# Eight-core transformer decoder on Trainium2: 603 matmuls of a zero block are taken off TensorE

## The chip, the cores and the metric

The kernel runs on all eight cores of one Trainium2 chip as a single program. Each core has a matrix engine (TensorE; PE in the profile, with PEld for its weight loads), VectorE (DVE), ScalarE (ACT), GpSimd (POOL) and a queue engine (SyncE, SP) that issues transfers. Each engine runs its own list of instructions in order, and engines wait for each other by semaphores. The metric is device time in microseconds of the slowest core.

TensorE's clock has two levels here, 1.2 GHz and 2.4 GHz. The profile shows the granted share of full speed: 1.00 is 2.4 GHz, 0.50 is 1.2 GHz.

## The reference

Four decoder layers work on a float32 activation of 4 x 512 tokens x 128 features. Each layer adds three sublayers to it: self-attention, attention to a context of 77 rows, and a feed-forward part. The kinds differ from layer to layer:

```python
x = x + _L0_attn_ref(_layernorm(x, axis=-1), ...)    # 16 heads of 8, ALiBi, causal
x = x + _L0_xattn_ref(_layernorm(x, axis=-1), ctx_1024, ctx_1024, mask, ...)   # relu weights, 16 heads of 8
x = x + _L0_ffn_ref(_layernorm(x, axis=-1), ...)     # 15 routed experts and a shared one
x = x + _L1_attn_ref(_layernorm(x, axis=-1), ...)    # full attention, 16 heads of 8, a small gating network
x = x + _L1_xattn_ref(ctx_1024, _layernorm(x, axis=-1), ...)   # 16 heads of 64, keys: tokens and context
x = x + _L1_ffn_ref(_layernorm(x, axis=-1), ...)     # int8 weights, gated, 384 hidden
x = x + _L2_attn_ref(_layernorm(x, axis=-1), ...)    # two attentions: global latent and window of 32, both with rope
x = x + _L2_xattn_ref(ctx_1024, _layernorm(x, axis=-1), ...)   # 8 heads of 64
x = x + _L2_ffn_ref(_layernorm(x, axis=-1), ...)     # a Fourier product
x = x + _L3_attn_ref(_layernorm(x, axis=-1), ...)    # causal, 16 heads of 64
x = x + _L3_xattn_ref(ctx_1024, ctx_1024, _layernorm(x, axis=-1), mask, ...)   # 16 heads of 8, context only
x = x + _L3_ffn_ref(_layernorm(x, axis=-1), ...)     # 8 experts, top 2, gated
```

## The kernel before, in words

Two cores share one batch entry. Up to layer 3 both compute all 512 tokens (four tiles of 128); from the last self-attention on each computes 256 tokens of its own (two tiles). Thirteen sublayers run one after the other (layer 2's self-attention is two of them), each a block of instruction lists, one list for each engine, with a barrier between blocks.

A sublayer begins with a norm (class Norm): VectorE takes statistics, ScalarE a root, VectorE scales four tiles, TensorE transposes them (line 633), ScalarE copies the result out as `xt`. Then TensorE projects queries, keys and values (`project_tensor`), and VectorE and ScalarE take the results out of PSUM and split them into rounded parts. "Thin" attentions have heads of 8, and a second small product (`spread`, lines 967 to 976) lays four heads out side by side; "wide" ones have heads of 64 and project two heads at a time.

The main loop of an attention is a list of steps that `plan` writes and that all engines follow. A score step (line 1345, mask at 1348) multiplies queries by keys into one of two banks, and VectorE takes the row maxima (line 1448). A guard step transposes the maxima (line 1364) and VectorE puts them into the query operand, so that the exponential can't overflow. An expo step (lines 1386 to 1394) multiplies again the other way round, and ScalarE takes the exponential (line 1535). A value step (line 1410) multiplies by the values, two expo steps later. The scores of the first two units (a unit is one or two heads) are computed ahead of the loop; while the first two units are in the loop, two score steps stand beside each expo step in a thin attention that works on all tiles, later fewer. After the loop `output_tensor` multiplies each tile by the output weights (lines 1548 and 1552) as soon as VectorE has divided it, and VectorE adds it to the activation.

Between these steps the kernel issues products of a constant identity block with a constant block of zeros, 128 x 512 in bf16, by the helper `keep_warm` (line 515). They write into PSUM banks that the next real product overwrites, and nobody waits for them or reads them. They stand: 8 (16 where the norm has two roots) ahead of the norm's transposes, and 2 behind them; 8 at three places of a rope attention; 4 behind the projections of a thin attention; 2 behind each score of the first two units and, in thin attentions, behind each score that is computed while the first two units are in the loop; 8 ahead of the first output tile and 3 ahead of each further one. In all 603 on each core.

Of the kernel before, what the change touches and what calls it, by code (L numbers as in the profile page):

```python
# [385 lines left out]
SCORE_BANK, EXPO_BANK, VALUE_BANK, TURN_BANK, OUT_BANK = 0, 2, 4, 6, 7  # L386
IDLE_BANK = EXPO_BANK

WARM_NORM, WARM_NORM_AGAIN, WARM_FEATURES, WARM_SCORE, WARM_END, WARM_OUT = 8, 8, 2, 2, 8, 3
WARM_ROPE, WARM_OPERANDS = 8, 4  # L390

RAMP = 2
OUT_BANKS = (OUT_BANK, TURN_BANK, SCORE_BANK, SCORE_BANK + 1)
# [13 lines left out]
class Core:  # L407
# [101 lines left out]

        e.activation(self.table_cells[:, cell:cell + 1], self.c("ones")[:, 0:1], function)  # L510

    def keep_warm(self, e, count, bank=IDLE_BANK):

        for _ in range(count):
            e.matmul(self.ps[:, bank, :], self.identity_b[:, :], self.idle[:, :], start=True, stop=True,  # L515
                     skip_group_check=True)

    def spread(self, name):

        at, wide, r = self.spread_at[name]  # L520
# [36 lines left out]
class Norm:  # L557
# [69 lines left out]

    def tensor(self, e):
        co, s = self.sub.core, self.sub.s
        co.keep_warm(e, WARM_NORM + WARM_NORM_AGAIN * (self.roots - 1))  # L630
        for i in range(self.tiles):
            e.wait_ge(s["normed"], i + 1)
            last = e.transpose(co.ps[:, TURN_BANK, i * 128:i * 128 + 128], co.xn[:, i, :], co.c("identity"))
        last.then_inc(s["turned"], 1)
        co.keep_warm(e, WARM_FEATURES)


RINGED = ("parts", "kc", "v", "spread")
# [2 lines left out]
class Attention:  # L641
# [106 lines left out]
    def plan(self):  # L748

        heads = self.heads  # L750

        ev = []

        def score_tiles(u):
            if self.relu or u >= len(self.units):
                return []
            return [(p, t) for p in self.units[u] for t in self.score_steps]

        def expo_tiles(u):
            return [(p, t) for p in self.units[u] for t in self.step_tiles]  # L760

        def value(pt):
            ev.append(("value",) + pt)
            if pt[1] == self.step_tiles[-1] and pt[0] % self.per_group == self.per_group - 1:
                ending.append([FINISH_LAG, pt[0] // self.per_group])

        ahead = 2
        for u in range(ahead):
            for st in score_tiles(u):
                ev += [("score",) + st, ("warm",)]  # L770
        if self.value_scale:
            ev.append(("ka", "out"))
        if not self.relu:
            ev.append(("guard", 0))
        waiting, ending = [], []
        late = {}
        for kind, side, c in self.late:
            by = max(0, self.unit_of[4 * c] - (1 if self.relu else ahead + 1))
            late.setdefault(by, []).append(("spread", side, c))
        for u in range(len(self.units)):  # L780
            tiles, scores = expo_tiles(u), score_tiles(u + ahead)
            done, guarded = 0, self.relu or u + 1 == len(self.units)
            for i, t in enumerate(tiles):
                ev.append(("expo",) + t)
                pair = {0: 1, 1: 2}.get(u, heads if u % 2 else u // 2 + 2)
                if self.wide and 2 * pair < heads and i < len(self.pair_kinds):
                    ev.append(("pair", self.pair_kinds[i], pair, len(self.pair_kinds) * pair + i))
                if i % 2 == 0 and late.get(u):
                    ev.append(late[u].pop(0))
                want = (i + 1) * len(scores) // len(tiles)  # L790
                if self.wide and u == 0 and i + 1 < len(tiles):
                    want = 0
                early = min(want, done + 1)
                while done < early:
                    ev.append(("score",) + scores[done])
                    ev += [("warm",)] * (u < RAMP and not self.wide)
                    done += 1
                waiting.append(t)
                if len(waiting) > VALUE_LAG:
                    value(waiting.pop(0))  # L800
                if not guarded:
                    ev.append(("guard", u + 1))
                    guarded = True
                while done < want:
                    ev.append(("score",) + scores[done])
                    ev += [("warm",)] * (u < RAMP and not self.wide)
                    done += 1
                for x in list(ending):
                    x[0] -= 1
                    if x[0] == -1:  # L810
                        ev.append(("lift", x[1]))
                        if x[1] % 2 == 0:
                            ending.remove(x)
                    if x[0] < -1:
                        ev.append(("divide", x[1] // 2, -2 - x[0]))
                        if x[0] == -1 - self.tiles:
                            ending.remove(x)
            ev += late.pop(u, [])
        for t in waiting:
            value(t)  # L820
        for left, g in ending:
            if left >= 0:
                ev.append(("lift", g))
            if g % 2:
                ev += [("divide", g // 2, i) for i in range(max(0, -1 - left), self.tiles)]

        count, self.steps = {}, []
        self.upto = {}
        for e in ev:
            k = e[0]  # L830
            if k in ("pair", "spread", "lift", "divide", "warm", "ka"):
                self.steps.append(e)
                continue
            self.steps.append(e + (count.get(k, 0),))
            count[k] = count.get(k, 0) + 1
            if k in ("score", "expo"):
                self.upto[(k, self.unit_of[e[1]])] = count[k]
            if k == "value":
                self.upto[(k, e[1] // self.per_group)] = count[k]
# [54 lines left out]
    def project_tensor(self, e):  # L894
# [12 lines left out]
            ksrc = co.sums[0:32, 0, :]  # L907
        if self.rope:
            self.rope_tensor(e, ksrc)
            co.keep_warm(e, WARM_ROPE, TURN_BANK)  # L910
            self.rope_means(e)
        self.ksrc = ksrc
        for job in self.jobs:
# [14 lines left out]

                e.wait_ge(s["rotated"], 2)
            self.project(e, job)  # L930

        if not self.wide:
            co.keep_warm(e, WARM_OPERANDS, TURN_BANK)

        e.wait_ge(s["taken_v"], self.taken(self.prepared(), "v"))
        e.wait_ge(s["taken_s"], self.taken(self.prepared(), "s"))
# [299 lines left out]
    def rope_means(self, e):  # L1236

        co, s = self.sub.core, self.sub.s
        for j in range(2):
            r = self.rope_rows(j)  # L1240
            e.wait_ge(s["squared"], j + 1)
            e.matmul(co.ps[r, (TURN_BANK, OUT_BANK)[j], :], co.c("head_mean")[r, r], co.o[r, j * N:j * N + N],
                     start=True, stop=True).then_inc(s["mean_square"], 1)
            co.keep_warm(e, WARM_ROPE, VALUE_BANK)

    def rope_vector(self, e, link):

# [57 lines left out]
    def attend_tensor(self, e):  # L1305
# [3 lines left out]
        for step in self.steps:  # L1309
# [4 lines left out]
                self.late_tensor(e, step)  # L1314
            elif kind == "ka":
                ka_tensor(self.sub, e, step[1])
            elif kind == "warm":
                co.keep_warm(e, WARM_SCORE, VALUE_BANK + 1)
            elif kind == "score":
                _, pos, t, _ = step  # L1320
                if not self.wide and pos % 4 == 0 and t == self.score_steps[0] and pos:
# [215 lines left out]
    def output_tensor(self, e):  # L1537
# [2 lines left out]
        pairs = self.heads // self.per_group // 2  # L1540
        biased = "bo" in self.sub.at
        for i in range(self.tiles):
            co.keep_warm(e, WARM_OUT if i else WARM_END)

            e.wait_ge(s["finished"], self.tiles * (pairs - 1) + i + 1)
            out = co.ps[:, OUT_BANKS[i], 0:128]
# [779 lines left out]
```

## Time and profile before

| | |
|---|---|
| two timed runs | 1159.95 and 1133.38 us, median 1146.66 us |
| the profiled execution | 1133.0 us; span of its slowest core, core 5, 1131.2 us |
| spans of the eight cores | 1121.2 to 1131.2 us, granted clock 0.952 to 0.964 |
| busy, core 5 | PE 1013.9 us (90%), DVE 667.2 us (59%), ACT 498.2 us (44%), POOL 47.8 us (4%) |
| matmul records, core 5 | 4651, of them 603 of line 515 |
| read from HBM | 19.62 MB, 17 GB/s over the span |

PE's busy time counts an instruction from its start to its modelled end, and the next one starts before that end; so a busy PE is not PE at its peak. The rows behind the argument stand in their own section below.

### The profile page before, as it was taken

What the parts mean: (1) busy time and instruction counts of PE and PEld (TensorE: products, weight loads), DVE (VectorE), ACT (ScalarE), POOL (GpSimd) and SP (SyncE); (2) the same over time, 40 slices, a digit from 0 to 9 for tenths busy, and PEclk for the clock granted to TensorE, in tenths of its full rate; (3) what the DMA queues carried; (4) which work ended last, traced back from release to release, by engine and by line L of the source; (5) the groups of instructions that cost most, each with busy time, mean ns of one, the idle gap of its engine ahead of it and who ended that gap; (6) DMA issues with size and microseconds to landing.
All of it is one profiled execution on the core that took longest, in us unless ns stands there. A gap on an engine that the chain in (4) does not pass through costs nothing. (4 is left out here: it accounts for less than half of the span.)

```text
span 1131.2 us, 13380 instructions; the slowest of 8 cores (1121.2 to 1131.2 us)
## 1 busy us (share of the span) xinstructions
PE 1013.9 (90%) x4651; PEld 620.1 (55%) x4651; DVE 667.2 (59%) x1446; ACT 498.2 (44%) x984; POOL 47.8 (4%) x53
## 2 busy tenths in 40 slices
PE   2999987989999889899987899879979998899988
PEld 1566533745555345455653566459635554677657
DVE  4555385565662666776636665466566854586444
ACT  1244452342444466655522234333357443675342
POOL 4000000000000200000031000000010000000100
PEclk9999978978999999999999899989999999899799
DMA  4000200020000000000000000100000002000400
GB/s 114 1 1 1 73 5 29 1 75 1 1 1 0 22 1 1 0 1 1 1 31 30 1 1 1 50 1 1 8 1 1 1 8 100 1 2 1 158 1 5
DMA packets 3355, 20.61 MB, mean 18 GB/s; under 512 B 653, under 2 KB 1114, under 8 KB 2522
## 3 DMA queue, kind: packets, MB, share of 16 engines
q1 hardware_dynamic: 3290, 19.75, 5.2%
q8 instruction: 39, 0.64, 0.2%
q14 instruction: 26, 0.21, 0.1%
HBM read 19.62 MB, written 0.13 MB: 17 GB/s over the span
## 5 line engine op out<-in xcount | busy, mean ns | idle before, releaser
L1410 PE MATMUL ps<-p,v 128*128 128x512 f32 (+6 forms) x944 | 364.2, 482 | 2.3 <-DVE p L1474 2.3
L1535 ACT ACTIVATE p<-ps 128x512 f32<-128x512 f32 (+6 forms) x392 | 197.9, 508 | 335.8 <-PE ps L1394 157.9
L515 PE MATMUL ps<-idle,identity_b 128*128 128x512 bf16 x603 | 178.7, 414 | 13.1 <-PEq L1612 9.1
L1410 PEld LDWEIGHTS ps<-p,v 128*128 128x128 f32 x944 | 161.5, 195 | 37.7 <-DVE p L1474 8.7
L1448 DVE TENSOR_REDUCE guard_thin<-ps 128x1 f32<-128x512 f32 (+4 forms) x256 | 122.2, 495 | 90.9 <-PE ps L1348 62.6
L1391 PE MATMUL ps<-q_heads,k_parts 128*128 128x512 f32 (+4 forms) x288 | 153.5, 547 | 7.2 <-DVE q_heads L1462 6.0
L1484 DVE RECIPROCAL sums<-sums 128x128 f32<-128x128 f32 x86 | 81.5, 948 | 71.2 <-ACT sums L1513 70.5
L1386 PE MATMUL ps<-q_high,k_both 128*128 128x512 f32 (+4 forms) x184 | 109.5, 596 | 2.2 <-DVE q_low L1457 2.1
L1345 PE MATMUL ps<-k_parts,q_heads 128*128 128x512 f32 (+4 forms) x256 | 104.9, 424 | 0.7 <-DVE guard_thin L1448 0.3
L1448 DVE TENSOR_REDUCE guard_wide<-ps 128x1 f32<-128x512 f32 (+1 forms) x128 | 82.3, 656 | 18.3 <-PE ps L1345 12.3
L515 PEld LDWEIGHTS ps<-idle,identity_b 128*128 128x128 bf16 x603 | 54.2, 105 | 70.4 <-issue 44.6
L1391 PEld LDWEIGHTS ps<-q_heads,k_parts 128*128 128x128 f32 x288 | 56.2, 195 | 42.9 <-issue 17.6
L1345 PE MATMUL ps<-k_both,q_high 128*128 128x512 f32 (+1 forms) x128 | 66.1, 520 | 8.6 <-DVE guard_wide L1448 2.9
L1345 PEld LDWEIGHTS ps<-k_parts,q_heads 128*128 128x128 f32 x256 | 52.4, 206 | 26.8 <-issue 19.8
L1388 PE MATMUL ps<-q_low,k_high 65*128 65x512 f32 (+4 forms) x184 | 65.7, 358 | 0.0
L1462 DVE TENSOR_TENSOR q_heads<-q_heads,ps 32x512 fp32r<-32x512 f32 (+1 forms) x80 | 50.4, 630 | 23.2 <-PE ps L1364 22.3
L1219 DVE TENSOR_TENSOR k_both<-ps,k_both 64x512 fp32r<-64x512 f32 (+1 forms) x56 | 32.2, 574 | 32.8 <-ACT k_both L1186 31.9
L1386 PEld LDWEIGHTS ps<-q_high,k_both 128*128 128x128 f32 x184 | 36.1, 196 | 26.3 <-issue 19.5
L1388 PEld LDWEIGHTS ps<-q_low,k_high 65*128 65x128 f32 x184 | 35.9, 195 | 23.1 <-issue 23.1
L1030 DVE CAST q_heads<-ps 32x512 fp32r<-32x512 f32 (+1 forms) x48 | 30.5, 636 | 23.6 <-PE ps L976 23.2
L1153 PE MATMUL ps<-xt,weights_odd 128*128 128x512 f32 x64 | 35.1, 630 | 9.2 <-DVE q_low L1219 6.8
L1219 DVE TENSOR_TENSOR q_low<-ps,q_high 64x512 fp32r<-64x512 f32 (+1 forms) x40 | 23.2, 580 | 32.6 <-ACT q_high L1186 31.9
(323 smaller groups left out, 1358.1 us busy)
## 6 DMA issues: line engine op xcount, KB each, us to landing
gate_up<-in_L_ffn_gate_up SPq DMA_DIRECT2D x1, 2816.0 KB, 16.4
weights_odd<-in_L_ffn SPq DMA_DIRECT2D x1, 2135.0 KB, 10.2
weights_odd<-in_L_attn SPq DMA_DIRECT2D x1, 2113.0 KB, 9.6
weights_odd<-in_L_xattn SPq DMA_DIRECT2D x1, 2050.0 KB, 9.7
weights_odd<-in_L_ffn SPq DMA_DIRECT2D x1, 1540.0 KB, 8.3
weights_odd<-in_L_xattn SPq DMA_DIRECT2D x1, 1359.0 KB, 6.8
weights_even<-in_L_xattn SPq DMA_DIRECT2D x1, 832.5 KB, 5.5
weights_odd<-in_L_attn_g SPq DMA_DIRECT2D x1, 816.5 KB, 5.5
```

Source lines behind the costliest of these rows:

```text
L515: e.matmul(self.ps[:, bank, :], self.identity_b[:, :], self.idle[:, :], start=True, stop=True, skip_group_check=True)
L1153: last = e.matmul(bank[:, 0:src.shape[1]], w("wq" if kind == "q" else "wk")[:, at], src, start=True, stop=True, skip_group_check=True)
L1219: e.tensor_tensor(low, self.pair_source(kind)[rows, 0:n], high, ALU.subtract).then_inc(s["low"], 1)
L1345: last = e.matmul(bank[:, at:at + m], q[r, qc + qt * 128:qc + qt * 128 + 128], k[r, kc:kc + m], start=True, stop=mask is None, skip_group_ ...
L1386: e.matmul(bank, co.k_both[:, kc:kc + 128], co.q_high[:, qc:qc + m], start=True, stop=False, skip_group_check=True)
L1388: last = e.matmul(bank, co.k_high[0:65, kc:kc + 128], co.q_low[0:65, qc:qc + m], start=False, stop=mask is None, skip_group_check=True)
L1391: last = e.matmul(bank, co.k_parts[:, kc:kc + 128], co.q_heads[:, qc:qc + m], start=True, stop=mask is None, skip_group_check=True)
L1410: last = e.matmul(ps[:, VALUE_BANK + g % 2, first:first + m], co.v[0:keys, self.v_cols(pos, t)], co.p[0:keys, n % 4, place], start=opens a ...
L1448: last = e.tensor_reduce(g[:, qt:qt + 1], bank[:, i * LOCAL:i * LOCAL + m], AX.X, ALU.max, negate=True)
L1462: last = e.tensor_tensor(q, q.bitcast(F32), ps[r, TURN_BANK, 0:self.nq], ALU.add)
L1484: link(e.reciprocal(sums, sums))
L1535: e.activation(co.p[0:keys, n % 4, 0:m], bank, ACT.Exp, scale=self.scale).then_inc(s["probs"], 1)
```

## The change

The helper and all its calls are taken out, with the constants that counted them and the "warm" steps of `plan`. The zero block and its fill by GpSimd stay. On the other engines nothing is added, taken away or moved; on TensorE the other instructions keep their order.

```diff
@@ constants
-WARM_NORM, WARM_NORM_AGAIN, WARM_FEATURES, WARM_SCORE, WARM_END, WARM_OUT = 8, 8, 2, 2, 8, 3
-WARM_ROPE, WARM_OPERANDS = 8, 4
@@ class Core
-    def keep_warm(self, e, count, bank=IDLE_BANK):
-
-        for _ in range(count):
-            e.matmul(self.ps[:, bank, :], self.identity_b[:, :], self.idle[:, :], start=True, stop=True,
-                     skip_group_check=True)
-
@@ Norm.tensor
-        co.keep_warm(e, WARM_NORM + WARM_NORM_AGAIN * (self.roots - 1))
         for i in range(self.tiles):
             e.wait_ge(s["normed"], i + 1)
             last = e.transpose(co.ps[:, TURN_BANK, i * 128:i * 128 + 128], co.xn[:, i, :], co.c("identity"))
         last.then_inc(s["turned"], 1)
-        co.keep_warm(e, WARM_FEATURES)
@@ Attention.plan
-                ev += [("score",) + st, ("warm",)]
+                ev.append(("score",) + st)
...
                     ev.append(("score",) + scores[done])
-                    ev += [("warm",)] * (u < RAMP and not self.wide)
                     done += 1
@@ Attention.project_tensor
             self.rope_tensor(e, ksrc)
-            co.keep_warm(e, WARM_ROPE, TURN_BANK)
             self.rope_means(e)
...
-        if not self.wide:
-            co.keep_warm(e, WARM_OPERANDS, TURN_BANK)
@@ Attention.rope_means
-            co.keep_warm(e, WARM_ROPE, VALUE_BANK)
@@ Attention.attend_tensor
-            elif kind == "warm":
-                co.keep_warm(e, WARM_SCORE, VALUE_BANK + 1)
@@ Attention.output_tensor
         for i in range(self.tiles):
-            co.keep_warm(e, WARM_OUT if i else WARM_END)
 
             e.wait_ge(s["finished"], self.tiles * (pairs - 1) + i + 1)
```

TensorE's list in the first self-attention, before, at two scores beside one expo step in the first unit (`ps<-idle,identity_b` is the zero block, `p,v` a value step, `q_heads,k_parts` an expo step, `k_parts,q_heads` a score):

```order
L1345 MATMUL ps<-k_parts,q_heads 128x128
L1348 MATMUL ps<-causal_b,identity_b 128x128
L515 MATMUL ps<-idle,identity_b 128x512 x2
L1410 MATMUL ps<-p,v 128x512
L1345 MATMUL ps<-k_parts,q_heads 128x256
L1348 MATMUL ps<-causal_b,identity_b 128x128
L515 MATMUL ps<-idle,identity_b 128x512 x2
L1391 MATMUL ps<-q_heads,k_parts 128x128
L1394 MATMUL ps<-causal_t_b,identity_b 128x128
```

The same place in the changed kernel (its lines are numbered lower):

```order
L1326 MATMUL ps<-k_parts,q_heads 128x128
L1329 MATMUL ps<-causal_b,identity_b 128x128
L1391 MATMUL ps<-p,v 128x512
L1326 MATMUL ps<-k_parts,q_heads 128x256
L1329 MATMUL ps<-causal_b,identity_b 128x128
L1372 MATMUL ps<-q_heads,k_parts 128x128
L1375 MATMUL ps<-causal_t_b,identity_b 128x128
```

The two pairs of zero products are gone, and the real ones follow each other in the order they had.

TensorE's list from the end of layer 1's wide attention over the next norm, before (`weights_odd,o` is the output product, `consts,xn` the transposes):

```order
L1410 MATMUL ps<-p,v 128x512 x3
L515 MATMUL ps<-idle,identity_b 128x512 x8
L1548 MATMUL ps<-weights_odd,o 128x128 x8
L515 MATMUL ps<-idle,identity_b 128x512 x3
L1548 MATMUL ps<-weights_odd,o 128x128 x8
L515 MATMUL ps<-idle,identity_b 128x512 x3
L1548 MATMUL ps<-weights_odd,o 128x128 x8
L515 MATMUL ps<-idle,identity_b 128x512 x3
L1548 MATMUL ps<-weights_odd,o 128x128 x8
```

And in the changed kernel:

```order
L1391 MATMUL ps<-p,v 128x512 x3
L1528 MATMUL ps<-weights_odd,o 128x128 x32
L1592 UNCONDITIONAL_BRANCH
L2082 UNCONDITIONAL_BRANCH
L624 MATMUL ps<-consts,xn 128x128 x4
L1941 MATMUL ps<-xt,spare 128x512 x6
```

Between the last value product and the transposes of the next sublayer only the 32 output products are left.

## Rows read from the trace of the kernel before

**Rows 1.** Cores view: span and mean granted clock of the slowest core.
```profile
core 5: 1131.2 us, clock 0.953
```

**Rows 2.** Page, costliest groups: the zero products (busy us, mean ns, idle before them).
```profile
L515 PE MATMUL ps<-idle,identity_b 128*128 128x512 bf16 x603 | 178.7, 414 | 13.1 <-PEq L1612 9.1
```

**Rows 3.** Timeline of PE: eight zero products at two norms (start, us, what).
```profile
20.40 3.57 PE L515 MATMUL ps<-idle,identity_b 128*128 128x512 bf16 x8 [0.69 <-PEq L1828]
...
133.22 1.89 PE L515 MATMUL ps<-idle,identity_b 128*128 128x512 bf16 x8 [0.93 <-PEq L1612]
```

**Rows 4.** Timeline of PE, layer 0's experts: one product before and after a clock change.
```profile
198.14 2.08 PE L1961 MATMUL ps<-xt,weights_odd 128*128 128x512 f32 x2
...
204.07 1.02 PE L1961 MATMUL ps<-xt,weights_odd 128*128 128x512 f32 x2
```

**Rows 5.** Windows, first two units of thin attentions: length, busy PE PEld DVE ACT POOL, clock.
```profile
39.80:61.30 21.50, 20.46 (x112) 12.18 (x110) 11.80 (x23) 5.28 (x11) 0.00 (x0) 1.00 0.00 0
...
260.70:281.50 20.80, 20.80 (x77) 10.61 (x75) 12.70 (x20) 4.78 (x8) 0.00 (x0) 0.91 0.01 1
...
633.80:654.20 20.40, 19.36 (x109) 11.62 (x107) 11.75 (x23) 4.68 (x10) 0.00 (x0) 1.00 0.00 1
...
754.20:766.70 12.50, 11.73 (x89) 9.24 (x87) 8.20 (x24) 2.88 (x6) 0.00 (x0) 1.00 0.00 1
...
1055.00:1066.00 11.00, 10.50 (x37) 6.89 (x35) 3.99 (x11) 1.52 (x4) 0.00 (x0) 0.50 0.45 162
```

**Rows 6.** Timeline of PE in the first of these stretches.
```profile
49.30 0.59 PE L515 MATMUL ps<-idle,identity_b 128*128 128x512 bf16 x2
49.54 0.41 PE L1391 MATMUL ps<-q_heads,k_parts 128*128 128x128 f32 x1
```

**Rows 7.** Windows, scores computed ahead of the loop in two thin attentions.
```profile
33.30:39.80 6.50, 6.50 (x34) 3.62 (x34) 3.39 (x8) 0.00 (x0) 0.00 (x0) 0.82 0.01 3
...
246.20:254.10 7.90, 7.90 (x27) 3.15 (x26) 5.57 (x11) 2.44 (x4) 0.00 (x0) 0.71 0.00 1
```

**Rows 8.** Timeline of PE, output of layer 1's wide attention.
```profile
571.82 0.81 PE L515 MATMUL ps<-idle,identity_b 128*128 128x512 bf16 x3
572.47 1.95 PE L1548 MATMUL ps<-weights_odd,o 128*128 128x128 f32 x16
```

**Rows 9.** Timeline, end of layer 2's first projections: last operand, first score.
```profile
625.94 0.60 ACT L1129 ACTIVATE k_parts<-ps 128x512 fp32r<-128x512 f32 x1 [0.81 <-PE ps L976]
...
627.16 0.67 PE L1345 MATMUL ps<-k_parts,q_heads 128*128 128x128 f32 x1
```

**Rows 10.** Windows, first real products of nine sublayers after their norm.
```profile
25.50:32.00 6.50, 6.50 (x28) 4.12 (x28) 2.75 (x7) 2.68 (x8) 3.41 (x2) 1.00 0.00 0
137.00:143.10 6.10, 4.58 (x24) 2.68 (x22) 3.27 (x7) 4.59 (x11) 0.00 (x0) 1.00 0.76 270
234.60:246.20 11.60, 10.15 (x88) 6.47 (x89) 6.82 (x27) 7.87 (x18) 0.00 (x0) 0.75 0.32 122
604.70:610.20 5.50, 4.82 (x11) 1.19 (x12) 1.73 (x3) 0.59 (x1) 4.15 (x3) 1.00 0.00 0
728.50:732.30 3.80, 3.80 (x9) 1.08 (x10) 1.71 (x3) 0.00 (x0) 0.00 (x0) 1.00 0.39 160
820.50:829.60 9.10, 7.25 (x18) 2.81 (x18) 5.47 (x12) 6.89 (x13) 4.82 (x2) 1.00 0.01 3
948.70:958.00 9.30, 8.52 (x21) 3.87 (x21) 4.89 (x8) 6.31 (x12) 0.00 (x0) 1.00 0.00 0
1047.60:1053.70 6.10, 6.10 (x33) 4.71 (x33) 1.89 (x5) 2.64 (x7) 2.56 (x3) 0.93 1.02 334
1092.00:1104.00 12.00, 10.44 (x53) 8.12 (x54) 5.51 (x23) 4.93 (x14) 0.00 (x0) 1.00 0.01 2
```

**Rows 11.** Windows, a stretch at the lower level in layer 0's context attention.
```profile
144.90:158.60 13.70, 12.74 (x20) 5.35 (x18) 10.82 (x17) 6.04 (x10) 0.00 (x0) 0.50 0.00 1
```

More of the change, by code:

```diff
@@ L805, in plan @@
                     ev.append(("score",) + scores[done])
-                    ev += [("warm",)] * (u < RAMP and not self.wide)
                     done += 1
@@ L830, in plan @@
             k = e[0]
-            if k in ("pair", "spread", "lift", "divide", "warm", "ka"):
+            if k in ("pair", "spread", "lift", "divide", "ka"):
                 self.steps.append(e)
```

## The prediction, on record before the changed kernel ran

> **What bounds the kernel now.** I read the cores view first, then the page, then the timeline of PE around line 515, and last the windows of the stretches in which zero products stand. The execution took 1133.0 us, the slowest core spanned 1131.2, so 1.8 lie around the span. Its mean granted clock of 0.953 [rows 1] means (1 - 0.953) x 2 x 1131.2 = 106 us at the lower of the two levels. PE is busy for 90% of the span, but 178.7 us of that are the zero products [rows 2]. Their true size is smaller: 512 columns are 0.213 us at 2.4 GHz and 0.427 at 1.2, and the eight of one norm, which overlap, span 1.89 us at the higher level and 3.57 at the lower [rows 3]. So all 603 hold TensorE for 130 us or somewhat more. Where TensorE waits for others anyway they cost nothing; where it is the bound they cost all of their time.
>
> Real products obey the clock in the same way: one pair at line 1961 takes 2.08 us at the lower level and 1.02 a few microseconds later at the higher [rows 4]. What the clock costs therefore depends on whether TensorE is the bound while it is low.
>
> So two sums stand against each other: zero products that stand on the path and go, and real products that will run at the lower level because nothing keeps TensorE busy in the norm's wait ahead of them.
>
> **What goes from the path.**
>
> First units of thin attentions. In the first of the five stretches PE is busy for 20.46 of 21.50 us, and VectorE only for 11.80 [rows 5]; an expo product follows at 49.54 on two zero products that began at 49.30 and overlap it [rows 6], so nothing but the queue was in its way. The stretch holds 32 zero products, 32 x 0.215 = 6.9 us. Without them 14.6 us are left, still more than VectorE's 11.80; I take 6.3. In layer 1 VectorE's 12.70 us is close to the 13.9 left: 5.5. Layer 2's global attention has 13.5 left over 11.75: 5.5. The window attention has 16 of them, 3.4 us: 3.0. Layer 3's context attention has 12 at the lower level, 5.1 us, in a stretch of 11.0 us with waits: 3.0. Together 23.3 us; nothing less than none of it (VectorE's next maximum late at once), nothing more than the 30.8 us that they hold the engine.
>
> Scores computed ahead of the loop. Here VectorE's maxima are close behind: 3.39 us of 6.50, 5.57 of 7.90 [rows 7]. The most that can go is 6.50 - 3.39 = 3.1 us; at the lower level real scores fill much of that. I take 1 us in each of three thin attentions (the third repeats the first row) and 1 us for the other four attentions together: 4 us.
>
> Output products. In layer 1's wide attention each group of three zero products holds the next sixteen records back by 572.47 - 571.82 = 0.65 us, without a gap [rows 8]: three groups, 1.9 us. Layer 2's wide attention shows the same with shorter products (1.2), layer 3's has one group (0.65), three thin ones with a bias give 0.5 each: 5.3 us together.
>
> Operands that are ready. Ahead of the first score of layer 2 ScalarE ends its copy at 625.94 + 0.60 = 626.54, and the score begins at 627.16, behind four zero products [rows 9]: about 0.5 us. Four thin attentions show this (2.0 us); the two rope attentions hold their first mean back by 0.6 each, and two norms with sixteen zero products their transposes by 0.65 each: 4.5 us.
>
> Sum: 23.3 + 4 + 5.3 + 4.5 = 37.1 us. The other groups, 8 ahead of the transposes in nine norms, 8 ahead of the first output tile, 2 behind the transposes, end before what they wait for, and cost nothing now: VectorE's norm and division and ScalarE's copy cover them. Their cover isn't needed later, as nothing is put in their place.
>
> **What comes onto the path.** After each sublayer TensorE has only some output products and four transposes until `xt` is there. The start of the trace shows what such a stretch does: the eight at 20.40, the first work after a long wait, run at the lower level [rows 3]. I expect the level to be low at the start of nearly every sublayer's projections. Nine of them run at the higher level now, wholly or for a part: their PE time is 6.50 + 4.58 + 10.15 + 4.82 + 3.80 + 7.25 + 8.52 + 6.10 + 10.44 = 62.2 us [rows 10]. If TensorE was the bound in all, and the level low to their ends, they would take 62.2 us more; if VectorE and ScalarE were, nothing. The row of 25.50 is PE without a break, that of 137.00 has ScalarE busy for 4.59 beside PE's 4.58, that of 234.60 is partly low already (0.75), and in the dense ones the level should come back before their end. I take half: 31 us.
>
> A term at each sublayer's end: the last output pair and the last transpose are 128 columns each, a quarter of the product of rows 4, whose price grows by (2.08 - 1.02) / 2 = 0.53 us; three times 0.13 is 0.4 us, and thirteen sublayers make 5 us (0 to 8).
>
> One row speaks on how dear a low clock is. For 13.70 us in layer 0's context attention the level is at 0.50; PE is busy for 12.74 us, but VectorE for 10.82 [rows 11]. At the higher level that stretch could end only 13.70 - 10.82 = 2.9 us earlier. The Trainium skill ("TensorE: Matmul & The Clock Gate", section "HAM oscillation — how this bites in real kernels") prices throttled time at one half, which would make 6.9 us of it, and 53 us of the 106. This row does not agree with that price.
>
> **Sum against the profiled execution:** 1133.0 - 37.1 + 31 + 5 = 1131.9, so **1132 us**. The two timed runs have a median of 1146.66, 13.7 above this execution, but lie 26.6 apart; the lower one, 1133.38, is the one that this execution is like. About 2% (22.7 us: 1110 to 1156) is what a measurement of this kernel can tell from no change.
>
> **Rivals.**
>
> *The level comes back early* (faster). Projections are dense, and scores without zero products between them follow each other more densely, so the clock could be up again after a microsecond or two of work. Then the nine stretches lose about 1.1 us each, 10 in all, the ends 3, and the heads of the loops give the full 3.1 us in three attentions, 43 instead of 37: 1133 - 43 + 10 + 3 = 1103 us. For it: at 198.14 to 204.07 dense products brought the level back without any zero products [rows 4]. Against it: in rows 11 the level stays low through 12.74 us of real PE work.
>
> *Each sublayer starts low and TensorE is the bound there* (slower). The mechanism is the norm's wait: with only the transposes in it, the projections, and after them the first 5 us of the five loop heads, run at 1.2 GHz to their ends, and no other engine covers it. Price: 62.2 us from rows 10, and half of 5 x 5 us from rows 5, 12.5: 1133 - 37 + 62 + 12.5 = 1171 us. It decides from the point at which these losses pass 37 + 23 = 60 us, nearly twice the 36 that I charge. For it: 0.50 over the whole stretch of rows 11, and PE without a break in the rows of 25.50, 728.50 and 1047.60. Against it: ScalarE's 7.87 of 11.60 and 6.89 of 9.10 us in rows 10. The Trainium skill, same page and section, tells of this very course, a kernel in which every burst after a wait began at half the clock.
>
> *The change does not take out what it says:* its list on TensorE has no zero product left and all else in the old order, so I give it no chance.
>
> **Chances.** My forecast, both sums nearly equal and the time within 2%, has 0.67. The early return has 0.14 (faster by over 2%), the low starts 0.19 (slower by over 2%). The unknown of the forecast is the share of 62.2 us: from a fifth (12) to four fifths (50), with 37 to 31 us gained, it spans 1133 - 37 + 12 + 3 = 1111 to 1133 - 31 + 50 + 5 = 1157. To hold 8 in 10 the range takes in half of the early return and little of the low starts: 1104 to 1158.
>
> **What would show it.** Per step: (1) the five loop heads shorter by 3 to 6 us each, with VectorE busy for four fifths or more of them; (2) the wide output of layer 1 shorter by about 2 us; (3) the nine stretches of rows 10 longer by 3 to 4 us on average, at 0.50 for most of their length; (4) the mean granted clock down from 0.953 to 0.86 to 0.91, some 250 us at the lower level in place of 106. Wrong would be: a granted clock that stays above 0.93 (then faster), or a main loop after its first two units, where no zero product stood, that runs at 0.50 for long (then slower than any case here).

## The result, and the profile after

The changed kernel takes 1155.25 us (median) beside 1132.32 us for the kernel before, measured together: ratio 1.0213, 95% interval 1.019 to 1.0235. It is slower by 2.1%, some 23 us; the forecast was no change at 1132. In some executions a pair of cores ends about 10 us later, and traces of such executions show it at a granted clock of 0.81 for some 80 us of layer 3; such cores are left out of the sums below, and executions without one are called undisturbed.

The cores view of the profiled execution (span, mean granted clock), the slowest core, to be read beside [rows 1]:

```profile
core 1: 1153.9 us, clock 0.849
```

The rows of [rows 5], same instructions, now (windows of core 1: length, busy PE PEld DVE ACT POOL, granted clock, DMA share, GB/s):

```profile
39.20:62.00 22.80, 21.07 (x81) 12.84 (x79) 11.71 (x23) 5.28 (x11) 0.00 (x0) 0.66 0.00 1
264.40:282.70 18.30, 17.01 (x48) 9.39 (x46) 12.93 (x21) 5.50 (x10) 0.00 (x0) 0.76 0.00 1
641.70:662.80 21.10, 19.37 (x79) 11.97 (x77) 11.79 (x23) 4.69 (x10) 0.00 (x0) 0.67 0.00 1
762.60:777.60 15.00, 13.88 (x73) 12.17 (x71) 8.31 (x22) 2.88 (x6) 0.00 (x0) 0.59 0.01 2
1077.40:1085.20 7.80, 6.18 (x23) 4.91 (x23) 4.18 (x12) 1.52 (x4) 0.00 (x0) 0.50 0.01 5
```

The first stretch lost 31 matmul records and is 1.3 us longer. PE is busy for the same 21 us, because its real products run at half speed for two thirds of it. The timeline of PE shows one value step in that stretch and the same shape 300 us later:

```profile
49.73 2.02 PE L1391 MATMUL ps<-p,v 128*128 128x512 f32 x2
...
361.43 1.02 PE L1391 MATMUL ps<-p,v 128*128 128x512 f32 x2
```

The rows of [rows 10] now (the first is left out, since the clock's records begin inside it):

```profile
137.60:144.90 7.30, 4.79 (x20) 3.02 (x19) 3.27 (x7) 4.81 (x11) 0.00 (x0) 0.83 0.69 242
237.80:251.30 13.50, 11.83 (x84) 7.41 (x85) 6.41 (x26) 7.42 (x18) 0.00 (x0) 0.50 0.27 109
610.30:620.10 9.80, 9.12 (x10) 1.83 (x10) 2.08 (x3) 1.22 (x2) 4.00 (x3) 0.50 0.00 0
737.10:743.80 6.70, 5.62 (x9) 1.54 (x9) 2.76 (x5) 0.63 (x1) 0.00 (x0) 0.72 0.19 79
831.30:842.80 11.50, 9.46 (x18) 3.81 (x18) 6.03 (x12) 7.21 (x14) 4.92 (x2) 0.78 0.00 1
962.80:973.70 10.90, 10.16 (x21) 4.66 (x21) 4.89 (x8) 6.32 (x12) 0.00 (x0) 0.85 0.00 0
1066.10:1077.40 11.30, 10.35 (x34) 7.79 (x34) 2.71 (x7) 3.41 (x9) 2.55 (x3) 0.50 0.96 363
1113.10:1126.60 13.50, 13.40 (x52) 10.38 (x53) 5.61 (x23) 4.97 (x13) 0.00 (x0) 0.76 0.00 1
```

By the clock's records of this core all eight begin at the lower level (0.50 or 0.51 in the first 2.5 us of each). Three stay there throughout; in the other five the level returns before the end. (Where zero products stood at a window's end, it now reaches to the next real product, so the lengths are not compared one by one; the table below does that.)

Every real matmul has its record, 4048 in both kernels, in the same order. So the span can be cut at the same instructions in each. The table is worked out from the trace's records: from the first record of a stage to the first of the next, mean over the cores. It gives the difference from the kernel before in us and, in brackets, the time at the lower level. "Heads" are the first two units in the loops of four thin attentions (the self-attentions of L0 and L1, and both of L2). Projections reach from a norm's transposes to the first score (to the loop in the context attentions of L0 and L3); the nine are those of [rows 10], with layer 3's feed-forward part as a whole, and the others are the feed-forward parts of L0 to L2 and the projections of L1's wide attention. An output reaches to the next norm's transposes. The clock's records of a core begin at its first rise, and what lies ahead of it is not in the brackets. Products there take the lower level's time (20.40 in [rows 3]), so the brackets lack some 10 us for the changed kernel and for the norms' out, and 1 to 2 us elsewhere.

| stages | before | changed | norms' out | norms' alone | norms' and scores' | heads' out | tuned |
|---|---|---|---|---|---|---|---|
| nine projections | 134.0 (20) | +18.9 (85) | +22.4 (69) | -2.8 (37) | -0.2 (43) | +1.1 (23) | +5.1 (33) |
| other projections | 88.3 (25) | +2.9 (41) | +2.6 (42) | -0.2 (24) | +0.3 (24) | -0.9 (21) | -1.8 (20) |
| scores ahead | 53.8 (13) | -3.8 (38) | -0.6 (11) | -3.5 (41) | +1.3 (17) | -0.5 (12) | -0.8 (11) |
| four heads | 75.4 (6) | -2.9 (40) | -1.2 (3) | -1.3 (47) | -11.6 (13) | -9.0 (18) | -7.8 (21) |
| L3 context loop | 24.7 (2) | +2.6 (13) | +1.8 (7) | +1.9 (11) | +2.1 (12) | +2.0 (10) | -0.7 (0) |
| L0 context and wide loops | 365.9 (26) | +4.5 (42) | -4.4 (15) | +2.6 (39) | -2.6 (19) | -3.5 (17) | -4.4 (15) |
| rest of thin loops | 253.3 (0) | 0.0 (0) | 0.0 (0) | 0.0 (0) | 0.0 (0) | 0.0 (0) | 0.0 (0) |
| transposes | 22.5 (0) | +2.1 (21) | +2.1 (22) | -2.0 (4) | -1.8 (5) | +0.1 (0) | +0.1 (0) |
| outputs | 82.0 (4) | -1.3 (51) | -1.2 (13) | +5.7 (53) | +7.3 (58) | +1.0 (6) | -1.1 (5) |
| sum | 1099.9 (96) | +23.0 (330) | +21.5 (180) | +0.4 (254) | -5.2 (190) | -9.8 (107) | -11.4 (105) |

In the changed kernel, 18.9 of the 23.0 us are the nine projections. The four heads gave 2.9, and layer 3's context loop, its head included, took 2.6 back; these five heads were to give 23.3. The five columns to the right belong to the experiments; two of them keep only the norms' zero products, or only those and the ones between the scores ahead.

### The profile page after: what moved, and what is told of

It reads as the page before. It is cut to its first block and busy times, and to the rows that moved or that the text cites. A ratio compares the mean times of both kernels' runs of the same rounds, so it can differ in the third digit from the quotient of the medians.

```text
span 1153.9 us, 12184 instructions; the slowest of 8 cores (1141.2 to 1153.9 us)
## 1 busy us (share of the span) xinstructions
PE 965.8 (84%) x4048; PEld 614.8 (53%) x4048; DVE 666.2 (58%) x1446; ACT 499.1 (43%) x984; POOL 47.8 (4%) x53
## 5 line engine op out<-in xcount | busy, mean ns | idle before, releaser
L1391 PE MATMUL ps<-p,v 128*128 128x512 f32 (+6 forms) x944 | 371.5, 490 | 2.5 <-DVE p L1455 2.5
L1326 PE MATMUL ps<-k_parts,q_heads 128*128 128x512 f32 (+4 forms) x256 | 112.0, 459 | 8.2 <-DVE guard_thin L1429 4.7
L1372 PEld LDWEIGHTS ps<-q_heads,k_parts 128*128 128x128 f32 x288 | 59.2, 206 | 41.5 <-issue 18.6
L1326 PEld LDWEIGHTS ps<-k_parts,q_heads 128*128 128x128 f32 x256 | 58.0, 228 | 37.9 <-issue 16.9
L624 PE MATMUL ps<-consts,xn 128*128 128x128 f32 x48 | 13.9, 432 | 48.3 <-DVE xn L599 44.5
L1137 PE MATMUL ps<-xt,weights_odd 128*128 128x512 f32 x64 | 39.2, 697 | 8.6 <-DVE q_low L1203 4.8
L1203 DVE TENSOR_TENSOR q_low<-ps,q_high 64x512 fp32r<-64x512 f32 (+1 forms) x40 | 23.2, 580 | 37.1 <-ACT q_high L1170 36.5
L1326 PEld LDWEIGHTS ps<-k_both,q_high 128*128 128x128 f32 x128 | 25.3, 199 | 32.7 <-issue 12.7
## 6 DMA issues: line engine op xcount, KB each, us to landing
gate_up<-in_L_ffn_gate_up SPq DMA_DIRECT2D x1, 2816.0 KB, 15.5
```

The costliest lines, as they stand in the source:

```text
L1137: last = e.matmul(bank[:, 0:src.shape[1]], w("wq" if kind == "q" else "wk")[:, at], src, start=True, stop=True, skip_group_check=True)
L1203: e.tensor_tensor(low, self.pair_source(kind)[rows, 0:n], high, ALU.subtract).then_inc(s["low"], 1)
L1326: last = e.matmul(bank[:, at:at + m], q[r, qc + qt * 128:qc + qt * 128 + 128], k[r, kc:kc + m], start=True, stop=mask is None, skip_group_ ...
L1372: last = e.matmul(bank, co.k_parts[:, kc:kc + 128], co.q_heads[:, qc:qc + m], start=True, stop=mask is None, skip_group_check=True)
L1391: last = e.matmul(ps[:, VALUE_BANK + g % 2, first:first + m], co.v[0:keys, self.v_cols(pos, t)], co.p[0:keys, n % 4, place], start=opens a ...
```

## The experiments

The theory after the result (A): a group of zero products decides the level of the stretch behind it. Those in the norms' waits cost nothing and decide the projections; those on the path cost their place, and the heads don't need their own. Rivals: a head needs its own (B); the groups only work together (C); or what counts is their place in the queue, not the clock.

**The heads' own 120 out**

```diff
-                    ev += [("warm",)] * (u < RAMP and not self.wide)
+                    ev += [("warm",)] * 0
```

> From the kernel before, the 120 zero products beside the scores of the first two units inside the loops of the five thin attentions are taken out; the 483 others stay. In the changed kernel these five loop heads ran at the lower level for 9 to 11 us each and gave back nearly nothing. Theory A, the level is carried in: what stands ahead of a head decides the level in it, and its own real products hold it. Then the heads run at 1.00 as before and are shorter by 3 to 6 us each, 18 to 23 us in all: 1109 to 1115 us where before has 1132. Theory B, a head needs its own zero products: the level falls within it, and it is as long as in the changed kernel: 1128 to 1133 us.

Measured: ratio 0.9958 (0.9926 to 0.999), 1131.02 us; its three undisturbed executions took 1120.6 to 1121.7, which is neither theory's time. The four heads are 9.0 us shorter. On a core where the level stayed up (windows of core 0, L0's head and L2's window attention):

```profile
39.00:56.60 17.60, 14.79 (x81) 9.28 (x79) 11.48 (x23) 5.28 (x11) 0.00 (x0) 1.00 0.00 1
...
740.50:751.70 11.20, 9.04 (x73) 7.85 (x71) 7.92 (x22) 2.88 (x6) 0.00 (x0) 1.00 0.00 1
```

B falls: 1.00 without zero products of their own. The gain is 21.5 - 17.6 = 3.9 us, not 6.3. PE is busy for 14.8 us, near the 14.6 of work that the prediction worked out, but the waits view of that stretch (who waited for what: us in total, times, longest) shows what is late next, VectorE's maxima:

```profile
PE ps L1345 <- DVE guard_thin L1448: 2.0, 3, 0.9
PE ps L1391 <- DVE q_heads L1462: 0.8, 1, 0.8
```

In layer 1 the head was still low for most of its length (0.71 on core 0), so A is not the whole of it.

**The norms' 162 out**

```diff
-WARM_NORM, WARM_NORM_AGAIN, WARM_FEATURES, ... = 8, 8, 2, ...
+WARM_NORM, WARM_NORM_AGAIN, WARM_FEATURES, ... = 0, 0, 0, ...
```

> From the kernel before, the 162 zero products ahead of and behind the norms' transposes are taken out; the 441 others stay. Theory A (the level is carried from the norm's wait into the projections and on into the loop's head): the projections lose what they lost in the changed kernel, about 19 us in nine stretches, and the heads, which keep their zero products, are longer than before by up to 3 us each: 1152 to 1166 us. Theory B (each stretch has the level that its own products give it): only the projections lose, and the zero products behind them bring the level back ahead of the heads: 1142 to 1151 us.

Measured: 1155.18 us, ratio 1.0206 (1.019 to 1.0222): the whole loss of the change, from 162 of the 603. The nine projections lose 22.4 us, three of them entirely low (windows of core 1; L1's and L2's global attention, L3's context attention):

```profile
238.40:252.40 14.00, 13.12 (x89) 7.93 (x89) 6.88 (x28) 7.92 (x18) 0.00 (x0) 0.50 0.25 101
611.90:625.10 13.20, 12.53 (x18) 3.22 (x19) 4.11 (x6) 1.84 (x3) 4.04 (x3) 0.50 0.00 0
...
1064.90:1076.50 11.60, 11.55 (x37) 8.22 (x38) 2.72 (x7) 3.38 (x9) 2.61 (x3) 0.50 0.88 359
```

The heads, with their own zero products, are not longer. So the level is not carried from the norm through to the head; A's price for the projections held, its price for the heads didn't.

**The outputs' 141 out**

```diff
-            co.keep_warm(e, WARM_OUT if i else WARM_END)
```

> From the kernel before, the 141 zero products ahead of the output products (8 ahead of the first tile, 3 ahead of each further one) are taken out; the 462 others stay. If they only cost their place, the outputs are shorter by 5.3 us in all and nothing else moves: 1127 us. If they hold the level through the output for the norm and the projections behind it, the level is low at the norm, its eight products take 3.6 instead of 1.9 us there, and some of the projections lose 1 to 3 us each: 1132 to 1148 us.

Measured: 1132.56 us, ratio 1.0017 (0.9985 to 1.0048). The outputs spend 50 in place of 4 us at the lower level and are 5.3 us longer in all. The transposes, the scores, the heads and the loops behind give as much back. Neither the 5.3 us gain of the prediction nor a loss.

**All 603 of one row**

```diff
-self.identity_b[:, :], self.idle[:, :]
+self.identity_b[0:1, :], self.idle[0:1, :]
```

> The kernel before with all 603 zero products in their places and of the same number of columns, but each of one row of the array (one partition of the identity and of the zero block) in place of 128. Their time in the queue stays; the work that they give the array nearly goes. If what the changed kernel lost is the clock (the zero products kept the array at work), the granted clock falls to 0.80 to 0.87 as in the changed kernel, and the time is the changed kernel's and the place of the zero products on top: 1160 to 1195 us. If it is their place in the queue (they space the real products, and hold them behind what VectorE and ScalarE have ready), all stays as before: 0.95 and 1132 us.

Measured: 1346.43 us, ratio 1.187 (1.183 to 1.191), granted clock 0.785 to 0.821. Slower than either theory's number. Core 7, L0's scores and first units (a window of 47 us; and from PE's timeline two zero products):

```profile
38.00:85.00 47.00, 46.23 (x117) 19.21 (x115) 13.63 (x25) 4.61 (x9) 0.50 0.00 1
...
55.09 1.03 PE L515 MATMUL ps<-idle,identity_b 1*128 1x512 bf16 x2
```

TensorE is busy for 46.23 of 47 us, and the level is the lower one throughout. The queue is held as before, even longer, and the clock is gone; the place in the queue does nothing for the time but cost.

**The norms' zero products alone**

```diff
-WARM_SCORE, WARM_END, WARM_OUT = 2, 8, 3;  WARM_ROPE, WARM_OPERANDS = 8, 4
+WARM_SCORE, WARM_END, WARM_OUT = 0, 0, 0;  WARM_ROPE, WARM_OPERANDS = 0, 0
```

> The changed kernel with the 162 zero products of the norms put back (8 or 16 ahead of the transposes, 2 behind), nothing else. Theory A (what stands in a norm's wait decides the level for the whole sublayer behind it): the projections are as in the kernel before, the heads of the loops as in the run without their own zero products (8.9 us shorter in all), the scores ahead 3.8 shorter, the outputs even: 1112 to 1122 us. Theory C (the groups need each other: behind the norm the small products of the spread and of the rope let the level fall, and without the zero products behind the projections it stays low through scores and head): the heads are as long as in the changed kernel and part of the projections too: 1128 to 1142 us.

Measured: 1132.72 us, ratio 0.9997 (0.9986 to 1.0008). The 441 other zero products together are worth nothing: what they hold of the path, the level gives back. Windows of core 7, three projections (L2's context attention, L3's self-attention, L3's experts) and two heads (L0, L2's window attention):

```profile
816.50:826.20 9.70, 7.27 (x19) 2.83 (x19) 6.03 (x12) 7.20 (x14) 3.92 (x2) 1.00 0.01 3
947.70:957.00 9.30, 8.56 (x21) 3.87 (x21) 4.89 (x8) 6.31 (x12) 0.00 (x0) 1.00 0.00 0
...
1090.80:1102.70 11.90, 10.47 (x54) 8.14 (x54) 5.51 (x23) 4.85 (x13) 0.00 (x0) 1.00 0.00 1
...
38.40:60.80 22.40, 20.66 (x82) 12.76 (x80) 11.78 (x23) 5.27 (x11) 0.00 (x0) 0.67 0.00 1
...
746.80:761.80 15.00, 14.05 (x73) 12.33 (x71) 8.31 (x22) 2.88 (x6) 0.00 (x0) 0.58 0.01 2
```

The projections are up, the heads as low as in the changed kernel: C. By the table the outputs lose 5.7 us here and the wide loops 2.6.

**The norms' 162 of one row**, the others whole (the same edit, for these two calls alone)

> The kernel before; the 162 zero products of the norms alone are of one row of the array in place of 128, in their old places and with the same columns; the 441 others stay whole. If taking the norms' zero products out cost 22 us because the clock falls, one row does the same: 1150 to 1165 us (the rows take 0.4 us each at the lower level and may hold the transposes back a little), with a granted clock near 0.92 as there. If what counts is that the queue is held, it is 1131 to 1134 us and 0.955.

Measured: 1172.82 us, ratio 1.036 (1.0308 to 1.0413), clock 0.906 to 0.921. The nine projections lose 23.3 us, as with the norms' zero products out (22.4). So it is not that the queue is held in the wait. The other 16 us that this run is longer than that one are mostly in the other projections (+10.1 against +2.6, nearly all of it in the feed-forward parts), the outputs (+4.1 against -1.2) and the wide loops (-1.1 against -4.4); why the feed-forward parts lose so much more is not settled.

**The rope's and the operands' 72 out**

```diff
-WARM_ROPE, WARM_OPERANDS = 8, 4
+WARM_ROPE, WARM_OPERANDS = 0, 0
```

> From the kernel before, the 72 zero products of the rope (three times eight in two attentions) and of the operands (four behind the projections of thin attentions) are taken out; the 531 others stay. If they only cost their place, as the prediction had it, the first scores and the rope's means come earlier, 3 to 4.5 us in all: 1128 to 1130 us. If they carry the level from the projections into the scores (theory C), scores and heads of the thin attentions start at the lower level: the scores are 1 to 2 us and the heads 1 to 3 us longer in each: 1136 to 1150 us.

Measured: ratio 1.0014 (1.0004 to 1.0025). The nine projections are 0.9 us shorter, the scores behind them 2.2 longer with 6 us more at the lower level: place and level cancel, and the heads, which had their own, are 0.6 us longer in all.

**A first attempt at a better version**

```diff
-WARM_NORM, ..., WARM_FEATURES, ..., WARM_OUT = 8, ..., 2, ..., 3
+WARM_NORM, ..., WARM_FEATURES, ..., WARM_OUT = 12, ..., 4, ..., 1
```

and no zero products in the heads.

> An attempt at a better version: no zero products in the loops' heads, 12 in place of 8 ahead of the transposes (20 in place of 16 where the norm has two roots), 4 in place of 2 behind them, and 1 in place of 3 ahead of each further output tile; the rest as before, 515 in all. Theory A: the longer cover in the norms' waits lies in idle time and holds the level for more of the sublayers' starts; with the heads' 8.9 us it gives 1110 to 1120 us. Theory C: the level in the heads depends on what is nearest to them, and the longer cover changes nothing or holds the transposes back by up to 0.9 us in ten norms: 1122 to 1134 us.

Measured: 1130.29 us, ratio 0.9983 (0.9966 to 1.0). The heads gave 7.7 us, but outputs with one zero product per tile fell to the lower level (23 us of them), where the twelve ahead of the transposes take 12 x 0.43 = 5.1 us: the outputs up to the transposes were 7.6 us longer.

**Heads out, kept in layer 3's context attention; and the tuned one**

```diff
+ev += [("warm",)] * (u < RAMP and not self.wide and self.sub.key == "L3_xattn")
```

and in the tuned one also one zero product per further output tile in layer 1's wide attention, and 12 ahead of the transposes of layer 1's feed-forward part.

> From the kernel before, the zero products inside the loops' heads are taken out in four thin attentions and kept in layer 3's context attention (491 left). In the run without any of them, the four heads were 8.9 us shorter, and layer 3's context attention lost 5 us in projections, loop and output, at the lower level. Theory A-C (each stretch lives on the level that the products nearest ahead of it give): layer 3's context attention is as before, and the four heads stay 8.9 us shorter: 1117 to 1122 us. If the 5 us there have another cause (the other moment at which this sublayer starts), it loses them again: 1121 to 1131 us, as the run without any.

> The same, and two further edits: one zero product in place of three ahead of each further output tile of layer 1's wide attention (in earlier runs its output was 1.0 to 1.3 us shorter with none or one), and 12 in place of 8 ahead of the transposes of layer 1's feed-forward part, where 1.3 us are idle between the zero products' end and the transposes; 489 left. If the level is up over the whole of that part, it is 1.5 us shorter, as in the run with 12 in every norm: 1114 to 1120 us. If both edits change nothing on the path: as the run before this one, within 1 us.

Measured: 1128.93 us, ratio 0.9895 (0.983 to 0.996), in its two undisturbed executions 1117.7 and 1118.4; and for the tuned one 1120.62 us, ratio 0.9879 (0.9827 to 0.993). Each is some 1% faster than the kernel before, with an interval clear of 1. That the tuned one beats its neighbour is not shown: their intervals overlap, and the neighbour's two undisturbed executions are the shortest. In the neighbour the four heads are 8.2 us shorter and layer 3's context loop is 0.2 longer, as expected. The tuned one's cores view, slowest and fastest core:

```profile
core 3: 1118.5 us, clock 0.951
...
core 7: 1108.0 us, clock 0.960
```

In it layer 3's context loop and layer 1's feed-forward part came out as expected (-0.7 and -1.5 us), the output too (-1.3). Layer 2's global projections did not: 26.2 in place of 22.5 us, half of them low. There the sublayer begins at another moment than in the run without this edit, which has 22.5.

**The norms' 26 behind the transposes out**

> From the kernel before, only the 26 zero products behind the norms' transposes are taken out; the 577 others stay. With all 162 of the norms gone the time rose by 23 us. If the 136 ahead of the transposes carry it, this one stays within 3 us of before: 1130 to 1136 us. If the two nearest to the projections matter in proportion to more than their number, 1137 to 1150 us.

Measured: 1137.8 us, ratio 1.0008 (0.997 to 1.0046). As expected if the eight ahead of the transposes carry most of it. The 26 are not idle, though: the nine projections are 4.9 us longer, with 10 us more at the lower level, and the wide loops (3.9), scores and outputs give that back.

**The heads' 120 alone, put back into the changed kernel**

> The changed kernel with the 120 zero products of the loops' heads put back, nothing else. If a zero product on the path at the lower level costs 0.43 us and the head's real products run at half speed beside it, the heads are longer than in both kernels, by 3 to 10 us each in L0, L1 and L2, until the level is back: 1160 to 1185 us. If they bring the level back within a few microseconds, the heads are as in the kernel before and the rest as in the changed kernel: 1155 to 1158 us.

Measured: 1161.9 us, ratio to before 1.0232 (1.0179 to 1.0285). The four heads take 84.6 us, 9.2 longer than before and 12.1 longer than in the changed kernel. Each head is 0.4 to 3.6 us longer than before, where 3 to 10 were expected. The zero products bring the level back sooner (28 in place of 42 us low, with what lies ahead of the first record counted as low), but at 0.43 us each, on the path, they cost more than that returns.

**Which of the two groups carries the heads**: the norms' with those between the scores ahead (270 in all), and the norms' with those of rope and operands (234)

> The zero products of the norms (162) and the two behind each score computed ahead of the loop (108), no others: 270 left. With the norms' alone the time was that of before, with heads 1.0 us shorter than there in all, and the scores ahead 4 us shorter. If the zero products nearest ahead of the head carry its level, the heads of L0, L1 and L2 are 6 to 9 us shorter than in the kernel before, and the scores as long as there: 1126 to 1131 us. If they don't, the heads stay as with the norms' alone and the scores cost 4 us more: 1134 to 1138 us.

> The zero products of the norms (162) and those of the rope and the operands (72), no others: 234 left. If the operands' four carry the level over the wait for the last operand into the scores and the head, the heads of L0, L1 and L2 are 6 to 9 us shorter than in the kernel before, and the scores ahead 3 us shorter: 1122 to 1128 us. If they don't, the heads are as with the norms' alone, and the rope's places cost 1 us: 1131 to 1135 us.

Measured: the first took 1124.2 and 1127.4 us in its two undisturbed executions, where the kernel before had 1130.7 and 1132.1 on that chip; there is no interval. Its heads (windows of core 7):

```profile
38.90:59.60 20.70, 17.89 (x80) 10.77 (x78) 11.47 (x23) 5.28 (x11) 0.00 (x0) 0.84 0.00 1
255.40:273.70 18.30, 17.02 (x48) 9.36 (x46) 12.93 (x21) 5.50 (x10) 0.00 (x0) 0.76 0.00 0
626.40:642.90 16.50, 13.68 (x78) 8.68 (x76) 11.32 (x23) 4.68 (x10) 0.00 (x0) 1.00 0.00 0
743.30:754.50 11.20, 9.04 (x73) 7.82 (x71) 7.92 (x22) 2.88 (x6) 0.00 (x0) 1.00 0.00 1
```

The four heads are 11.6 us shorter than before on the mean of the cores, and the last two at 1.00. With the operands' zero products instead, the four heads are 73.3 us, 2.1 shorter than before and low again for 44 us, and the scores 6 us shorter in those four attentions; the recorded time is 1144.41 us, ratio 1.0031 (0.9992 to 1.007), with six of the eight cores of the trace at 0.81 in layer 3. So, with the norms' in place, the zero products between the scores ahead hold the heads, and those of the operands don't. The scores' without the norms' were not tried.

## Why the prediction was wrong

The two opposed sums were the right ones, but one term failed, and with it the sign.

1. **First units, 23.3 us: failed.** In the change they gave 2.6 (five heads), and 2.3 went again in the loop of layer 3's context attention right behind. Two parts. At the higher level only 9.1 of 14.8 us came in the three heads that held it (3.9 of 6.3 in L0, 3.9 of 5.5 in L2's global attention, 1.3 of 3.0 in its window attention), because maxima on VectorE are late next, which the prediction named only as its lower bound. And in the change the level was low for some 46 us of the five heads: the same three took 22.80, 21.10 and 15.00 us there, beside 17.60, 16.50 and 11.20 at 1.00, so the level took 13.6 us, more than the place gave. The forecast charged the lower level to the projections and none to the heads; only the slow rival did, with 12.5 us. Two terms of one sum were worked out at different clocks. (The bound of 30.8 us on this term is 29.2 by its own parts, and four of layer 3's twelve products stand ahead of its loop; neither changes this.)
2. **Scores ahead, 4 us:** 3.8 measured, although at the lower level for 38 of 50 us. In layer 0 TensorE waited 0.2 us in all for a maximum there (core 1): its own real products at the lower level filled most of the place, as the prediction took it.
3. **Outputs, 5.3 us:** 1.3. The level falls there too (51 in place of 4 us). Layer 1's wide attention gave 1.0 of the 1.9.
4. **Operands, rope and norms, 4.5 us:** taken out alone, their 72 products cost 1.3 us of net time by the table, not a gain. In the change they lie inside the projections' figure and can't be told apart.
5. **Nine projections, 31 us:** 18.9, that is 2.1 for each, not 3 to 4. That the level is low at their start held in all eight rows shown, but five of them are only partly low. The 65 us more at the lower level would be 32 us if TensorE were the bound in all of them (an estimate, half of the 65), so other engines, and what left the path there (item 4), cover some two fifths. With the norms' zero products alone out they cover less: 22.4 us for 49 us more, or 56 with what lies ahead of the first record.
6. **Sublayers' ends, 5 us:** the transposes' 2.1, and what is in the outputs.
7. **Not in the sum:** 4.5 us in the wide loops and layer 0's context loop, 2.9 in the other projections, which are at the lower level at their start or soon after it.

The working of the signs, to be compared with 1133.0 - 37.1 + 36: by the table -2.6 + 2.3 - 3.8 - 1.3 + 18.9 + 2.9 + 4.5 + 2.1 = +23.0.

Of what should show it, the granted clock was to be 0.86 to 0.91 with 250 us at the lower level; it was 0.849 to 0.870 with 330. VectorE was to be busy for four fifths of the heads; in the first it was for half (11.71 of 22.80). The slow rival's mechanism, low starts, is what happened, at 1155 and not 1171: it had the level low to the projections' ends and no other engine covering it, 62 us, and neither held. That 1155 lies just inside the range that ended at 1158 is luck: that end was made of 50 us lost in the projections and 31 gained, where 18.9 were lost there and some 5 gained (2.6 - 2.3 + 3.8 + 1.3).

The price of the clock differs by place. The first head's 22.80 us at 0.66 beside 17.60 at 1.00 are 5.2 us for some 15.5 us at the lower level, 34%; layer 2's two heads give 33 and 31% in the same way. In [rows 11] it was at most 2.9 of 13.70 us, 21%, and in the nine projections without the norms' zero products 22.4 us for 49 to 56 us, 40 to 46%. Over the whole change 234 us more at the lower level came with 23 us net, as what left the path is in it too. The Trainium skill ("TensorE: Matmul & The Clock Gate", section "HAM oscillation — how this bites in real kernels") prices throttled time at one half, which would make an estimate of 117 us for the 234. The nine projections come near to that price; the heads, [rows 11] and the whole do not reach it. The course that it tells, each burst after a wait beginning low, the runs do bear out: all eight rows of the changed kernel begin low, and with the norms' zero products alone out three projections are at 0.50 from end to end.

What stays open: why the feed-forward parts lose some 9 us with one-row products in the norms, and how the moment at which a sublayer begins moves the level in it by 3 to 4 us (layer 2's projections in the tuned version).

## What to carry to other kernels

Work that keeps the clock up is worth having where TensorE waits anyway, and little where it stands on the path: here 162 such products in the norms' waits were worth 23 us, and 441 others nothing. When one edit both frees an engine and lowers its clock, every freed stretch is to be costed at the clock that the edit leaves it, the gains as well as the losses. Each place is to be tried by itself: here the norms' was worth 23 us, the heads' cost 9 in the heads, the outputs' and the rope's and operands' were even, and those between the scores ahead, beside the norms', made the heads 10 us shorter. The two best versions (ratios 0.9895 and 0.9879, not told apart) took out four heads' worth and kept nearly all the rest.

## What was not expected of the hardware

Zero products of one row held TensorE busy for 46.23 of 47 us without bringing the level up, and two of them spanned 1.03 us there; a busy PE in the profile's page does not say that the clock is up.

The granted clock also took a value between its two levels: 0.81, on both cores of a pair at once, for some 80 us of layer 3's self-attention, with that loop 81.4 in place of 75.0 us long on the other cores of the same trace (the run without the heads' zero products, cores 2 and 3). What brings it on was not tried.
